# A mixture-of-experts block on one core: weight loads on another queue, packed tables, deeper buffers and preloaded tiles

## The diff under test

**Experts.** The weight loads are issued by SP instead of ACT, on the same semaphore value; behind each of the first 27 SP loads one x2 tile into a buffer that lives until `finish`, and at the end four h tiles. `ctab` packs an expert's first tile and its number of tiles into one entry. A new table `pair` packs the buffer halves of a tile and the one before it with its expert's number; PE reads one entry per tile, and its loop is turned so that this read stands ahead of `down`. ACT's wait for raw weights moves into the tile loop, and `result` copies the scatter's indices before it waits for `down`.

```diff
 @block.sync
-            sp.dma_start(idn[:], const[:, C_ID:C_ID + P]).then_inc(const_in, 16)
+            for e in range(E - 1):
+                sp.wait_ge(wl_ready, e * 3 + 3)
+                load_expert(sp, raww, e % 2, w1[(e + 2) % E], w2[(e + 2) % E], raw_in[e % 2])
+                if e < X2N:
+                    sp.dma_start(x2[:, e], x2_t[e]).then_inc(x2_in, 16)
+            for i in range(HS):
+                sp.dma_start(hs[:, i], h_t[NS + i, :, 0:M]).then_inc(hs_in, 16)
```

ACT at the start of an expert and in its tiles (DVE reads its bounds in the same way):

```diff
-                    act.wait_ge(wl_ready, e * 3 + 3)
-                    load((e + 2) % E, s)
-                    t0 = act.value_load(ctab[0:1, bass.ds(e, 1)], min_val=0, max_val=XT)
-                    t1 = act.value_load(ctab[0:1, bass.ds(e + 1, 1)], min_val=1, max_val=XT)
-                    wait_apart(act, raw_in[1 - s], j * 32 + 32 * (s + 1))
-                    with act.Fori(0, t1 - t0) as r:
+                    t0, n = tiles_of(act, e)
+                    with act.Fori(0, n) as r:
...
                         with act.If(r < 3):
+                            wait_apart(act, raw_in[1 - s], j * 32 + 32 * (s + 1))
                             nc.scalar.copy(wh[:, 1 - s, third(r)], raww[:, 1 - s, third(r)]).then_inc(wh_ready, 1)
```

PE's tile before, cut, and the round that takes its place:

```diff
-            def tile(t, s, landed, first=False):
-                behind = 0 if first else weights_of(t - 1)
-                pe.wait_ge(hl_done, t + 1)
-                transpose_x(t + 1, 1 - s, landed)
-                here = expert_of(pe, t)
...
+            def round_of(t, s, landed, first=False):
+                behind, ahead, parts = places(t + 1)
+                if not first:
+                    pe.wait_ge(y_ready, t)
+                down(t - 1, behind)
+                pe.wait_ge(hl_done, t + 2)
+                transpose_x(t + 2, s, landed)
+                transpose_act(t)
+                pe.wait_ge(wl_ready, parts)
+                gate_up(1 - s, ahead)
```

```diff
+            for s in range(1, 4):
+                sp.dma_start(hb[:, s], h_t[s, :, 0:M]).then_inc(h_in[s], 16)
...
-                sp.wait_ge(t_done, i - 1)
-                sp.dma_start(hb[:, i % 2], h_t[i, :, 0:M]).then_inc(h_in[i % 2], 16)
+                sp.wait_ge(t_done, i - 3)
+                sp.dma_start(hb[:, i % 4], h_t[i, :, 0:M]).then_inc(h_in[i % 4], 16)
...
-            pool.wait_ge(e_hi, 1)
-            nc.gpsimd.tensor_tensor(wel[:, 0], raww[:, 0], weh[:, 0].bitcast(F32), ALU.subtract).then_inc(e_lo, 1)
+                if n == NH + SPLIT_AT:
+                    first_weights()
...
+            for s in range(2):
+                gather_rows(nc, xg, s, h_d, idx, xg_in)
```

```diff
                 nc.gpsimd.tensor_tensor(rstd[:, s:s + 1], ve[:, s:s + 1], half[:], ALU.pow).then_inc(rstd_ready, 1)
+                pool.wait_ge(rstd_ready, n + 1)
+                nc.gpsimd.tensor_scalar(shift[:, s:s + 1], mv[:, s, 0:1], rstd[:, s:s + 1], -1.0, ALU.mult, ALU.mult).then_inc(shift_ready, 1)
...
-                v.wait_ge(rstd_ready, n + 1)
-                nc.vector.tensor_scalar(a0[:, s], a0[:, s], mv[:, q, 0:1], rstd[:, q:q + 1], ALU.subtract, ALU.mult).then_inc(nrm_ready, 1)
...
+            def normal(n):
+                s = n % NL
+                act.wait_ge(shift_ready, n + 1)
+                nc.scalar.activation(a0[:, s], a0[:, s], ACT.Identity, bias=shift[:, s:s + 1], scale=rstd[:, s:s + 1]).then_inc(nrm_ready, 1)
```

More of the change, by code:

```diff
@@ L801, in landed_apart, with route @@
     eng.wait_ge(sem, value)
-def route(nc, sg, su, sd, w1, w2, const, topi, coef, ids, etab, ctab, wsh, wsl, raww, weh, wel, x2_d, h_d, acc_d):
+def route(nc, sg, su, sd, w1, w2, const, topi, coef, ids, etab, pair, ctab, idn, idx, xg, xg_in, wsh, wsl, raww, weh, wel, x2, hs, x2_d, h_d, acc_d):
     with ExitStack() as ctx:
@@ L811, in sem, with carve @@
             return ctx.enter_context(nc.semaphore(name))
-        cst = sb("cst2", [P, C_W])
-        gate, dense, part = sb("gate", [P, NTILE, K]), sb("dense", [P, NTILE, E]), sb("part", [P, NTILE, E])
+        room, used = x2[:].rearrange("p t m -> p (t m)"), [0]
+        def carve(*shape):
+            n, at = 1, used[0]
+            for x in shape:
+                n *= x
+            used[0] = at + n
+            part = room[:, at:at + n]
+            return part if len(shape) == 1 else part.rearrange("p (a b) -> p a b", a=shape[0])
@@ new lines, in route @@
+        cst, gate, blank = carve(C_W), carve(NTILE, K), carve(HW)
+        dense, part, tot, cumA, cumB, place = (carve(NTILE, E) for _ in range(6))
+        osb = carve(4, M)
+        sl, ac, listf, empty = carve(FS), carve(FS), carve(XW), carve(XW)
+        idxf, slotf, tilef, posf = (carve(NTILE, K) for _ in range(4))
+        ntf, ca, cb, base, starts, lens = (carve(E) for _ in range(6))
+        etf, tok, negm, spare, gs, gr = (carve(n) for n in (XW, NTILE, NTILE, 1, NTILE, NTILE))
+        hb = hs
@@ L833, in route @@
[L833 to L837, removed]
+        rawl = raww[:].rearrange("p s c -> p (s c)")
+        hotp = rawl[:, 0:K * NTILE * E].rearrange("p (k t e) -> p k t e", k=K, t=NTILE)
+        over = rawl[:, 0:XW * E].rearrange("p (t e) -> p t e", t=XW)
@@ new lines, in route @@
+        second_h, second_l = weh[:, 1], wel[:, 1]
+        selp = second_h[:, 2 * M:4 * M].rearrange("p (s k n) -> p s k n", s=2, k=K)
+        hTh = second_h[:, 4 * M:6 * M].rearrange("p (s c n) -> p s c n", s=2, c=MC)
+        hTl = second_l[:, 4 * M:6 * M].rearrange("p (s c n) -> p s c n", s=2, c=MC)
+        aTh, aTl = (second_l[:, n * M:(n + 1) * M].rearrange("p (c n) -> p c n", c=MC) for n in (2, 3))
+        selt = [w[:, 0:K * XW].rearrange("p (k n) -> p k n", k=K) for w in (second_l, second_h)]
@@ L1282, in _, with experts @@
             mm(I[:, 0:XW], zero[:, 0:P], zero[:], start=False, stop=True).then_inc(listed, 1)
-def experts(nc, w1, w2, const, h_d, acc_d, ids, etab, ctab, raww, wh, wl):
+def experts(nc, w1, w2, x2_d, h_d, acc_d, ids, etab, pair, ctab, idn, idx, idy, xg, yb, x_in, y_out, raww, wh, wl, x2, x2_in, hs, hs_in):
     with ExitStack() as ctx:
@@ L1440, in _ @@
             result(n - 1)
-            for s in range(2):
-                act.wait_ge(raw_in[s], 32 * (E // 2 + 1))
         @block.vector
```

365 lines of the change are left out of this document (206 added, 159 removed).

## What the kernel has to compute

```python
x = x + layernorm(attention(layernorm(x)))          # unchanged stage
# second layer; below, x is layernorm(x), 4096 tokens of 512
h = rmsnorm(x) * norm_w
scores = softmax(h @ router_w.T)                    # 32 experts
topk_w, topk_ids = top_k(scores, 4)                 # normalised to sum 1
g, u = split(h[tokens of expert e] @ w1[e])         # w1: 512 x 512, e = 0..31
y = (silu(g) * u) @ w2[e]                           # w2: 256 x 512
routed = sum over a token's 4 experts of topk_w * y
shared = silu(h @ sg) * (h @ su) @ sd               # 512 x 512 each
out = x_before + layernorm(x + routed + shared)
```

## The kernel as it stood

| | |
|---|---|
| median of 3 runs | 4088.24 us (4085.34 to 4090.75) |
| the profiled execution's own time | 4077.8 us |
| its span in the trace | 4076.0 us, mean granted clock 0.937 |
| `attention` | 0 to 2693 us |
| `route` | 2693 to about 3010 us |
| `experts` | about 3010 to 3939 us |
| `finish` | 3939 to 4076 us |
| busy over the span | PE 3519.3 (86%), PEld 2972.2 (73%), DVE 2383.7 (58%), ACT 1521.4 (37%), POOL 1451.8 (36%) |

### Its profile

The page is one execution under the profiler, slowest core; times in us unless marked ns, Lnnn a source line. Parts: engine busy times, 40 slices in busy tenths (PEclk is TensorE's granted clock), DMA queues, the critical chain, the costliest instruction groups (busy, mean ns, idle before and its releaser), DMA issues. The chain is left out here.

```text
span 4076.0 us, 71805 instructions
## 1 busy us (share of the span) xinstructions
PE 3519.3 (86%) x20373; PEld 2972.2 (73%) x20375; DVE 2383.7 (58%) x5056; ACT 1521.4 (37%) x3428; POOL 1451.8 (36%) x1537
## 2 busy tenths in 40 slices
PE   6999995999997799999699999857978888888867
PEld 5888885888886788888588888746866666666645
DVE  5666666666666666666666666675534434434437
ACT  2444342444443244444243443321224444434420
POOL 2333330333332133333133333333134444444445
PEclk9999996999998799999699999968999999999988
DMA  1000002000002000000200000163236666666666
GB/s 52 28 17 15 25 20 91 14 15 28 17 15 81 27 28 14 15 28 17 94 14 15 28 14 15 53 230 104 80 96 133 147 136 147 147 131 147 134 190 240
DMA packets 184209, 288.97 MB, mean 71 GB/s; under 512 B 16656, under 2 KB 69264, under 8 KB 183856
## 3 DMA queue, kind: packets, MB, share of 16 engines
q1 hardware_dynamic: 125840, 155.87, 11.6%
q0 software_dynamic: 32416, 78.43, 10.4%
q10 hardware_dynamic: 25600, 50.34, 3.8%
HBM read 203.57 MB, written 81.02 MB: 70 GB/s over the span
## 5 line engine op out<-in xcount | busy, mean ns | idle before, releaser
L424 DVE TENSOR_TENSOR ptl<-TP,pth 128x512 fp32r<-128x512 f32 (+1 forms) x640 | 407.9, 637 | 280.8 <-ACT pth L560 270.1
L560 ACT CAST pth<-TP 128x512 fp32r<-128x512 f32 (+1 forms) x640 | 349.3, 546 | 300.0 <-PE TP L696 296.3
L282 POOL TENSOR_SCALAR oTh<-onorm 128x256 fp32r<-128x256 f32 x256 | 104.3, 407 | 999.0 <-DVE onorm L430 999.0
L613 PE MATMUL O<-pth,vh 128*128 128x256 f32 (+1 forms) x1280 | 399.8, 312 | 22.7 <-DVE ptl L424 22.7
L274 POOL TENSOR_TENSOR work<-work,cst 128x320 f32<-128x320 f32 x128 | 132.9, 1038 | 734.6 <-ACT work L544 734.6
L412 DVE TENSOR_REDUCE negmax<-S 128x1 f32<-128x384 f32 (+7 forms) x512 | 382.2, 748 | 15.1 <-PE S L681 10.2
L613 PE MATMUL S<-wph,xTh 128*128 128x512 f32 (+1 forms) x1024 | 354.4, 346 | 6.7 <-DVE xTl L369 6.7
L615 PE MATMUL O<-pth,vl 128*128 128x256 f32 (+1 forms) x1280 | 359.4, 281 | 0.0
L614 PE MATMUL O<-ptl,vh 128*128 128x256 f32 (+1 forms) x1280 | 358.3, 280 | 0.0
L614 PE MATMUL S<-wpl,xTh 128*128 128x512 f32 (+1 forms) x1024 | 347.0, 339 | 0.0
L615 PE MATMUL S<-wph,xTl 128*128 128x512 f32 (+1 forms) x1024 | 345.7, 338 | 0.0
(11 more groups left out here) (264 smaller groups left out, 9631.3 us busy)
## 6 DMA issues: line engine op xcount, KB each, us to landing
raww<-in_L_ffn_w_dram ACTq DMA_DIRECT2D x32, 1024.0 KB
prob<-in_L_attn_x_dram SPq DMA_DIRECT2D x9, 2048.0 KB, 9.5
stage<-in_L_attn_w_aq_dram SPq DMA_DIRECT2D x68, 256.0 KB, 2.8
stage<-in_L_attn_w_ao_dram SPq DMA_DIRECT2D x64, 256.0 KB, 2.6
raww<-in_L_ffn_w_dram ACTq DMA_DIRECT2D x32, 512.0 KB
a<-acc_d SPq DMA_DIRECT2D x64, 256.0 KB, 4.7
acc_d<-blank SPq DMA_DIRECT2D x1, 8448.0 KB, 30.3
x_d<-racc SPq DMA_DIRECT2D x4, 2048.0 KB, 14.2
```

The costliest lines, as they stand in the source:

```text
L424: nc.vector.tensor_tensor(ptl[:, n % 2, 0:w], TP[:, n % 2, 0:w], pth[:, n % 2, 0:w].bitcast(F32), ALU.subtract).then_inc(tp_lo, 1)
L560: nc.scalar.copy(pth[:, n % 2, 0:w], TP[:, n % 2, 0:w]).then_inc(tp_hi, 1)
L613: mm(out, ah, bh, start=first, stop=False)
```

## Expected

The prediction took TensorE's pauses in the expert stage as the bound (6.27 us a tile against 4.95). Gains of 160 (experts), 10 (route) and 30 (finish) off 4077.8 gave 3878; with 10.4 for the median, 3888, range 3840 to 3950.

## Measured

New time over old: 0.957, so faster.

The changed kernel takes 3912.24 us (median of 4 runs, 3905.76 to 3916.4) against 4086.97 before (4 runs): a ratio of 0.957, 95% interval 0.9553 to 0.9586, or 175 us less. The forecast was 3888 and its range 3840 to 3950. The profiled execution took 3912.98, its span is 3911.2 us.

What follows compares the result with a forecast made beforehand.

Steps and rivals of the forecast that it cites:

- (a): Experts: one PE table load per tile, hidden behind gate_up's matmuls, replaces two; gain 111 us, bound 51.
- the prediction's witness: Experts: in an undisturbed tile the x transposes follow down without idle time despite an etab load between, so loads can hide.
- the choice between weight-load and matmul rows: Experts, sizing PE's table loads: weight-load rows give 111 us, matmul rows 51; the prediction took 111.
- (b): Experts, change of expert: ACT loses two DMA issues and one ctab load, about 1.5 us at 31 changes, 47 us.
- the rounding: Experts: the sum 158 taken as 160 us, for pauses from the clock that follow the longer gaps.
- (c, d): Experts: weight transfers on SP, issued about 1.5 tiles later, cost nothing; more traffic raises DMA share from 0.63 to about 0.81.
- transfers late: Rival, experts: at DMA share 0.81 scatters land later, POOL's buffers run out, gathers follow late; 3948 or over 4008, chance 0.12.
- the forecast 158: Experts: gain of 111 us from PE's table load plus 47 from the change of expert.
- Route: Route stage: early h loads +10 us, POOL's split in round 15 costing 4, end pause 4 shorter; gain 10 (0 to 17).
- the nine operations for packing: Route, DVE: nine added operations on at most 162 columns, 2 us in all, hidden beside TensorE's 24 rounds.
- Finish: Finish: start 4 us sooner, normalisation on ACT, POOL at 2.6 us a tile; gain 40, taken as 30 us.
- the coupling of DVE and PE: Finish: groups with a shared tile still couple DVE and PE, so the gain of 40 us was taken as 30.

Runs made afterwards that it cites:

- the loads in thirds: Changed kernel with SP loading each expert's weights in three 512 KB DMAs, one in each of three tiles, instead of one burst: 3875.54 us, ratio 0.9491.
- Experiment 7: Kernel with weight loads in thirds, PE reading its packed entry twice more, ahead of the x transposes and between them and the activations' transposes: 3907.65 us.
- experiment 3: Changed kernel with POOL's gather placed ahead of the wait for the scatter of two tiles before, instead of behind it: 3910.56 us.
- experiment 9: Changed kernel with DVE normalising again in finish, as in the kernel before, and POOL making no shift: 3917.19 us.

## Review

### Why the prediction came out as it did

**PE's table read (a).** That the 111 us ahead of the transposes go came true, nothing of them is left. My reason was half of it. Two reads at the old places bring back 55 us of idle time, so the rest was something else. By the order of the instructions the branch at the end of PE's loop over pairs of tiles (L1565) stood between `down` and the transposes too, at every second tile; the turned loop has it inside `gate_up`. In the kernel before:

```profile
L1565 PEldq COMPARE_BRANCH  x71: 76/208/250, 3041.4 to 3920.0; - x71
```

There are 71 branches of 0.2 us, with register work around them, and the read behind one takes 0.71 us, any other 0.31 (medians). The trace of the kernel before says where the 52.7 us ahead of the x transposes stand: 49.6 of them, in 71 places, in a tile behind a branch, and 3.1, in ten places, in the other tiles, which have the same read there. So the read alone was hidden, as the prediction's witness (a tile without a branch) showed, and the branch with its longer read was not. Of the 58.6 ahead of the activations' transposes 37.5 stand in tiles behind a branch and 21.2 in the others. No kernel with the branch alone put back was run, so what it is worth in time is not shown. As for the choice between weight-load and matmul rows: from the loads alone on SP to the loads in thirds the stage falls by 859.9 - 754.5 = 105 us, the idle time of the weight loads ahead of transposes and `down` by 69.0 + 52.5 + 46.5 + 5.9 - 39.8 - 21.4 = 113, that of the matmuls by 35.5 + 31.3 + 24.4 + 1.8 - 22.1 - 10.0 = 61. Experiment 7 agrees: against the loads in thirds the stage grows by 29.8, all idle time of the weight loads by 29.0, that of the matmuls by 7.3. So the reading of the Trainium skill (Perfetto Trace Analysis, section Identifying the Most-Contended Engine) that I followed, weight loads and not matmuls, is borne out by the idle time of this stage. What was wrong was to call all of that idle time the price of the reads.

**The change of expert (b).** Right in kind and under-sized. I gave the DMA issues 0.96 us, 30 in all; alone on SP they were worth 47 us of the stage in the kernel before, and in the changed kernel, against the loads in thirds, 68. Part of that is the clock: TensorE's time at its lower level goes with the pauses (61 us before and 7 with the loads alone on SP; 65 with the loads on ACT and 3 in thirds), which may be worth 27 of the 47 and 31 of the 68. I had folded that into the rounding. The second `ctab` read, 0.6 forecast, measured 0.5.

**The transfers (c, d): this is the step that failed.** "Cost nothing" compared the moment of issue with the moment of use of the weights themselves, and there it was right: nothing waits for raw weights. It did not ask who shares the DMA engines at the new moment. The burst now falls on a gather whose lead is two tiles less POOL's and DVE's part, 6.1 us, and which then needs 7.6. Against the loads in thirds that costs 34 us of the stage (788.9 - 754.5; 25 to 34 by the four profiles), 37 by the medians. The rival "transfers late" was this in part, but it named the scatters and the amount of traffic. POOL's waits for scatters came to 110.6 us where they were 121.3: 59.7 ahead of a scatter and 50.9 ahead of a gather, before 119.9 and 1.4. Taking the gathers out from behind them changed nothing (experiment 3). The gathers' own landing was it, and not the amount: the DMA share was 0.72 and not 0.81, and with the loads in thirds, where rows are hardly late, 0.77.

Without the burst the stage falls by 906.6 - 754.5 = 152, next to the forecast 158, and that is in part luck: put back one by one, the DMA issues and the second `ctab` read make 68 + 16 = 84 of it, where (b) had 47, which leaves 68 for (a), where I had 111. (Whether single edits add up like that was not tried.)

**Route.** -8.4 for -10, with other parts: the waits for h inside the stage are gone, and in their place TensorE waits for DVE's hTl (21.2 us) and gate product (19.6), which stand behind DVE's masks, counts and tables. Early h is worth 6 us of the stage, not 10, and nothing that the medians show. I had stopped at the first thing that is late next (the gate product) and not looked at what DVE does ahead of it. One term there was badly off: I gave the nine operations for packing 2 us in all, hidden. The six that make `pair` (L1127 to L1132) fill DVE from 2760.28 to 2772.40, 12.1 us, beside POOL's 128x1024 operations, and the longest wait of TensorE in the stage stands right behind them:

```profile
2760.28 2.38 DVE L1127 TENSOR_SCALAR pair<-etab 128x162 int32<-128x162 int32 x1
...
2771.61 0.79 DVE L1132 CUSTOM_DVE_ANT_0 pair<-pair,ids 128x324 uint16<-128x324 uint16 x1
...
2772.43 0.69 DVE L1043 TENSOR_TENSOR x<-x,S 128x512 f32<-128x512 f32 x1
...
2773.17 1.12 PE L1279 MATMUL TP<-idn,x 128*128 128x128 f32 x4 [15.10 <-DVE x L1043]
```

What it would give to make `pair` elsewhere, and what the split in round 15 costs, was not tried. At the end the pause shrinks by 4.4 for 4.

**Finish.** POOL at 2.6 us a tile: measured 1.29 + 0.96 + 0.27 and short waits, 2.57 from one addition to the next.

```profile
L1722 POOL TENSOR_TENSOR a<-a 128x512 f32<-128x512 f32 x32 | 41.3, 1292 | 7.7 <-DMA a<-acc_d 7.7
L1715 POOL TENSOR_TENSOR rstd<-ve,half 128x1 f32<-128x1 f32 x32 | 30.6, 956 | 5.8 <-DVE ve L1758 5.8
L1768 DVE TENSOR_TENSOR ob<-a,x 128x512 f32<-128x512 f32 x27 | 26.9, 996 | 0.4 <-DMA out_dram<-ob 0.4
...
L1717 POOL TENSOR_SCALAR shift<-mv,rstd 128x1 f32<-128x1 f32 x32 | 8.5, 265 | 3.2
```

The shift, which no row of before showed, took 0.27 (I took 0.3). DVE was busy for 81.0 us where I had 71.4: its addition of the residual took 0.996 us a tile and not 0.717 as before. The stage starts sooner by 20.4 - 14.7 = 5.7 us for 4. The gain is 40 and not 30: the 10 that I took off for the coupling of DVE and PE were not lost. Normalising on ACT makes some 8 of the 40 (one profile; the medians differ by 5, with intervals that overlap); the early start 6; the preloads, the two O banks and the order of the groups, not tried one by one, the rest.

### What to carry to other kernels

When a transfer moves, look not only at who needs it but at who is in flight at its new moment: compare the lead of the small transfers (here 6.1 us) with their landing time beside a burst (7.6). If work comes in thirds, load it in thirds. Price the operations that make a packed table where they will run (here 12 us on DVE, right ahead of what TensorE waits for). And an engine's idle time until "issue" covers all that its sequencer does there, branches too; a table read put back alone tells how much of it is the read.

### What the hardware showed that I had not expected

In `experts` TensorE ran at 1.2 GHz for 61 us of the kernel before, for 20 of the changed one and for 3 with the loads in thirds (the stretch in which the stage begins left out; mean granted clock 0.96, 0.98, 0.99): it went with the pauses, and half of the 41 us between the first two, up to 20 of the 175, came back that way. And in `finish` the same DVE addition takes 0.996 us where POOL is busy for 81 us, and 0.765 where it is busy for 73 (experiment 9); POOL's root 0.956 and 0.782, but POOL's own addition the other way, 1.292 and 1.465. I have not taken this further.
